# A fused scan, MLP, gated recurrence and expert kernel on eight cores: input steps of later chunks and two weight products taken later in TensorE's order

**Profile.** How to read it: one execution, slowest core, us unless ns; L and a number is a source line. 1 busy time by engine, 2 the same in 40 slices (tenths; PEclk the granted TensorE clock), 3 DMA queues, 4 the chain that set the end, 5 groups by cost and what they waited for, 6 DMA issues and landing times.

```text
span 257.3 us, 4589 instructions; the slowest of 8 cores (240.7 to 257.3 us)
## 1 busy us (share of the span) xinstructions
PE 233.2 (91%) x1170; PEld 192.5 (75%) x1170; DVE 176.6 (69%) x355; ACT 182.7 (71%) x442; POOL 127.1 (49%) x175
## 2 busy tenths in 40 slices
...
GB/s 152 215 163 76 252 158 6 24 64 48 222 178 3 141 164 27 84 0 41 126 0 1 166 1 0 1 4 0 0 3 0 0 0 3 1 0 0 4 0 82
DMA packets 6057, 15.49 MB, mean 60 GB/s; under 512 B 848, under 2 KB 2704, under 8 KB 6032
## 3 DMA queue, kind: packets, MB, share of 16 engines
...
## 4 chain that ended last, share of the span: by engine, by line
PE 76%; DVE 6%; issue 6%; ACT 5%; POOL 3%; DMA 2%; DVEq 0%; POOLq 0%; ACTq 0%
PE bank L523 55%; PE bank L627 11%; PE bank L622 3%; DVE state L1118 2%; DVE prod L1126 2%; DMA V<-in_vecs 2%; PE bank L584 2%; POOL state L966 2%; PE bank L535 1%; PE bank L660 1%; ACT xn L732 1%; PE bank L642 1%; PE bank L605 1%; ACT xn L739 1%; PE bank L569 1%
## 5 line engine op out<-in xcount | busy, mean ns | idle before, releaser
L966 POOL TENSOR_TENSOR state<-du,b_sb 128x512 f32<-128x512 f32 x64 | 81.1, 1280 | 9.9 <-DVE prod L1126 8.2
L1118 DVE TENSOR_TENSOR_SCAN state<-bank,carry,state 128x256 f32<-128x256 f32 x96 | 67.0, 735 | 0.0
L842 ACT ACTIVATE bank<-delta,neg_a 128x256 f32<-128x256 f32 x128 | 55.6, 471 | 5.3 <-DVE state L1118 4.6
L1126 DVE TENSOR_TENSOR prod<-state,bank 128x512 f32<-128x512 f32 x64 | 43.3, 676 | 13.3 <-PE bank L622 12.3
L627 PE MATMUL bank<-C,prod 128*128 128x128 f32 x256 | 42.4, 310 | 0.0
L976 POOL TENSOR_TENSOR root<-ssq,minus_half 128x2 f32<-128x2 f32 x20 | 14.0, 703 | 57.3 <-ACT xn L732 57.3
L627 PEld LDWEIGHTS bank<-C,prod 128*128 128x128 f32 x256 | 35.8, 160 | 3.1 <-issue 0.8
L728 ACT ACT_TABLE_LOAD x28 | 35.9, 1283 | 2.6 <-issue 2.1
L523 PE MATMUL bank<-h,H 128*128 128x256 f32 x128 | 34.3, 423 | 0.0
L523 PE MATMUL bank<-g,H 128*128 128x256 f32 x128 | 33.9, 419 | 0.0
L523 PEld LDWEIGHTS bank<-h,H 128*128 128x128 f32 x128 | 26.3, 214 | 4.6 <-issue 0.8
(11 more groups left out here) (140 smaller groups left out, 335.9 us busy)
## 6 DMA issues: line engine op xcount, KB each, us to landing
...
```

What stands on the lines that cost most here:

```text
L842: nc.scalar.activation(da_of(k, d), delta[:, d, t0:t0 + T], ACT.Exp, scale=neg_a[:, d * NS + n:d * NS + n + 1]).then_inc(mine(step), 1)
L966: last = nc.gpsimd.tensor_tensor(state[:, k % RING, :, 0:T], du[:, :, t0:t0 + T], b_sb[:, g % SLOTS, None, i * T:(i + 1) * T].to_broadcast ...
L1118: last = nc.vector.tensor_tensor_scan(tile, da_of(k, d), tile, carry[:, n, d:d + 1] if c else 0.0, ALU.mult, ALU.add)
L1126: last = nc.vector.tensor_tensor(prod[:, k % PRODS, :, 0:T], state[:, k % RING, :, 0:T], c_of(k)[:, None, :].to_broadcast([P, ND, T]), ALU ...
```

**Timings so far.**

- time, median of three: 259.73 us
- the profiled execution's own time: 259.23 us
- span of the slowest core in it: 257.3 us
- spans of the eight cores: 257.2, 257.3, 243.3, 241.6, 241.5, 242.0, 240.7, 243.8 us
- granted TensorE clock of cores 0 and 1, and of the others: 0.870; 0.965 to 0.986
- busy: TensorE, VectorE, ScalarE, GpSimd: 233.2, 176.6, 182.7, 127.1 us
- mean of one scan (256 columns) and of one product (512): 735 ns, 676 ns

**Task.**

```python
# block 0, first half: a selective state-space scan
h  = layernorm(x) * (1 + ca) + sa
xs, z = split(h @ W_in.T)                  # 256 + 256 channels
u  = silu(causal_conv(xs, 4 taps))
d_in, B, C = split(u @ W_x.T)              # 256, 16, 16
delta = softplus(d_in @ W_dt.T + b_dt)
state = state * exp(delta * A) + delta * B_t * u     # for each of 1024 steps, 16 states per channel
y  = (sum_n state * C_t + u * D) * silu(z)
x  = x + ga * layernorm(y @ W_out.T + h)
# block 0, second half: MLP 128 -> 512 -> 512 -> 512 -> 128 with per-channel scales
h  = layernorm(x) * (1 + cb) + sb
h  = silu(h @ w1) * (h @ w2); h = gelu(h @ h1); h = gelu(h @ h2)
x  = x + gb * (h @ w3)
# block 1, first half: a gated linear recurrence over 16 heads
xp = layernorm((layernorm(x) * (1 + ca) + sa) @ W_in.T)
alpha, beta = sigmoid(xp @ W_gate.T)       # h_t = tanh(eig) * alpha_t * h_(t-1) + beta_t * xp_t
x  = x + ga * (h_all @ W_out.T)
# block 1, second half: top 2 of 8 experts of rank 64
h  = layernorm(x) * (1 + cb) + sb
x  = x + gb * sum_top2(gate * gelu(h @ W1[e]) @ W2[e])
```

**Change tried.** No step is added or removed; only the orders change, and the banks of steps. On TensorE the output fold, the ten modulation columns and the input steps of the third and fourth chunk now come behind the first ticks, and `bc.0` comes ahead of `dt.0.0` and `dt.0.1`. The lists of the other engines and of the DMA queue are new as well. Beginning and end of P, the beginnings of A, V and G, and all of D:

```diff
--- before
+++ after
 ORDERS = {
     "P": """
-icen.0@5 wcf.0@6 wcf.1@7 modp@5 itr.0@6 dtf.0@7 dtf.1@6 conv.0.0@7 conv.0.1@6 z.0.0@7 dt.0.0@6 dt.0.1@7 bc.0@5
-outf@6 icen.2@7 icen.1@5 mod2@6 icen.3@7 c.0 itr.1@5 y0.0 itr.2@6 conv.1.0@5 itr.3@6 conv.1.1 z.1.0@6 c.1 ys.0
-conv.2.0@7 c.2 z.2.0@6 c.3 z.3.0@5 conv.2.1 c.4 ys.1 ys.3 c.5 bc.1@6 c.6 ys.2 dt.1.0@5 ys.5 dt.1.1 c.7
-conv.3.0@6 conv.3.1 c.8 ys.7 ys.4 c.9 bc.2@5 c.10 dt.2.0@7 ys.9 ys.6 c.11 ys.8 c.12 dt.2.1 c.13 ys.11 c.14 ys.12
-dt.3.0@6 c.15 ys.10 ys.14 ys.13 ys.15 c.16 dt.3.1 turn.0@7 y0.1 c.17 cen.0.0@7 c.18 ys.17 ys.16 bc.3@6 c.19
-tr.0.0@7 ys.18 c.20 cen.0.1@7 c.21 ys.20 c.22 ys.19 ys.21 c.23 tr.0.1@7 ys.22 gate.0.2@7 c.24 gate.0.3 up.0.2@6
-c.25 ys.23 c.26 gate.0.0@5 ys.25 gate.0.1 up.0.3 c.27 c.28 up.0.0@7 up.0.1 ys.24 c.29 ys.27 ys.26 c.30 ys.29
-ys.28 h1.0.2@7 c.31 h1.0.3 ys.30 c.32 ys.31 h1.0.0@6 turn.1@7 y0.2 ys.32 c.33 h1.0.1 c.34 cen.1.0@7 c.35 ys.34
...
-turn.3@4 cen.0.4@5 cen.1.3@3 cen.3.0@4 h2.2.0@7 h2.2.2@0 tr.3.0@4 tr.0.4@3 tr.1.3@5 cen.3.1@4 h2.2.3 e1.0.0@5
-tr.3.1@4 gts.1@3 lg.0@4 up.3.0@2 gate.3.0@6 up.3.1 gate.3.1 gate.3.2@4 up.3.2@3 gate.3.3 up.3.3 h2.2.1 h1.3.2@3
-h1.3.0@4 h1.3.3 h1.3.1 down.2@0 ao.1@4 h2.3.2@3 h2.3.0@0 cen.2.2@4 h2.3.1 h2.3.3 cen.1.4@4 tr.2.2@0 down.3@3
-cen.2.3@0 tr.1.4@4 cen.3.2@3 sw.0@5 lg.1@4 e1.0.1@7 tr.3.2@3 tr.2.3@0 cen.3.3@3 gts.2@0 e1.1.1@7 tr.3.3@3
-e1.1.0@0 gts.3@3 ao.2@7 cen.2.4@7 cb.0@0 ao.3@3 tr.2.4@7 sw.1@5 cen.3.4@3 lg.2@7 e1.2.1@4 tr.3.4@3 e1.2.0@4
-lg.3@3 e1.3.1@0 sw.2@4 e1.3.0@3 cb.1@7 sw.3@3 cb.2@4 cb.3@3
+icen.0@5 wcf.0@6 itr.0@5 modp@7 wcf.1@6 conv.0.0@5 conv.0.1@6 dtf.0@7 bc.0@6 icen.1@7 dtf.1@5 z.0.0@6 dt.0.1@5
+itr.1@7 dt.0.0@6 conv.1.0@7 conv.1.1 c.0 z.1.0@6 c.1 c.2 dt.1.0@6 dt.1.1 y0.0 c.3 ys.2 ys.1 ys.0 c.4 bc.1@6 c.5
+ys.3 c.6 c.7 ys.4 icen.2@6 c.8 outf@7 c.9 ys.7 icen.3@5 ys.5 c.10 ys.6 itr.2@6 mod2@7 c.11 z.2.0@6 ys.8 c.12
+ys.9 ys.11 c.13 ys.10 conv.2.0@6 ys.13 c.14 conv.2.1 c.15 ys.12 ys.14 ys.15 bc.2@6 c.16 dt.2.0@7 c.17 dt.2.1
+c.18 turn.0@6 cen.0.0@6 y0.1 c.19 ys.18 c.20 ys.19 ys.16 ys.17 itr.3@7 c.21 tr.0.0@6 conv.3.0@7 c.22 cen.0.1@6
+z.3.0@5 c.23 conv.3.1 tr.0.1@6 c.24 ys.22 ys.20 gate.0.0@6 gate.0.1 c.25 ys.21 c.26 ys.23 ys.24 c.27 ys.25
+up.0.0@6 up.0.2@5 c.28 up.0.1 gate.0.2@7 ys.26 c.29 ys.28 up.0.3 gate.0.3 c.30 bc.3@6 ys.29 c.31 ys.27 dt.3.0@7
+ys.30 ys.31 dt.3.1 c.32 turn.1@5 c.33 y0.2 h1.0.2@6 cen.1.0@5 h1.0.3 c.34 h1.0.0@7 ys.32 tr.1.0@5 c.35 ys.33
+ys.34 c.36 h1.0.1 c.37 cen.1.1@5 ys.36 ys.35 c.38 h2.0.0@7 c.39 h2.0.2@6 tr.1.1@5 h2.0.1 c.40 h2.0.3 c.41 ys.37
...
+gate.3.0@4 gate.3.2@7 up.3.0@0 gate.3.1 gate.3.3 up.3.2@2 up.3.1 up.3.3 tr.1.3@4 h2.2.1 gts.1@2 h1.3.2@4
+h1.3.0@6 h1.3.3 h1.3.1 down.2@4 h2.3.0@6 cen.2.2@4 h2.3.2@2 h2.3.1 tr.2.2@4 h2.3.3 cen.2.3@4 ao.1@6 down.3@2
+cen.1.4@6 cen.3.2@2 tr.2.3@4 e1.0.0@3 tr.1.4@6 tr.3.2@2 lg.1@6 cen.3.3@2 gts.2@4 e1.1.0@6 tr.3.3@2 gts.3@2
+sw.0@6 ao.2@4 e1.0.1@2 cen.2.4@4 e1.1.1@0 ao.3@3 tr.2.4@4 sw.1@7 cen.3.4@3 lg.2@4 e1.2.0@0 e1.2.1@6 tr.3.4@3
+cb.0@0 lg.3@3 e1.3.0@6 e1.3.1@7 sw.2@3 cb.1@6 sw.3@7 cb.2@3 cb.3@7
 """,
     "A": """
-nega isq.0 cond wconv.1 imod.0 u.0.0 u.0.1 zs.0.0 sexp.0 bcf.0 sln.0 bch.0 da.2.0 isq.2 isq.1 bcm.0 skip.0.1
-inrm.2 da.1.1 skip.0.0 inrm.1 isq.3 da.0.1 da.0.0 imod.1 inrm.3 da.2.1 da.1.0 imod.2 imod.3 da.3.0 da.3.1 u.1
...
+cond isq.0 imod.0 wconv.1 nega u.0.0 u.0.1 bcf.0 bch.0 isq.1 inrm.1 zs.0.0 bcm.0 sexp.0 sln.0 imod.1 da.2.1
+da.1.0 da.1.1 da.0.1 da.2.0 da.0.0 u.1 zs.1.0 skip.0.0 da.3.0 da.3.1 da.4.1 da.4.0 da.5.0 da.5.1 da.6.1 skip.0.1
...
 """,
     "V": """
-cdiag.0 nega2 cdiag.1 inrm.0 wconv.0 vin wdtx.0 wdtx.1 clip.0.0 clip.0.1 del.0.0 del.0.1 bcr.0 woutc du.0 bcl.0
-vprep sc.0.0 sc.0.1 sc.1.0 prod.0 sc.1.1 sc.2.0 sc.3.0 prod.1 sc.3.1 sc.2.1 prod.2 sc.4.0 prod.3 sc.4.1 sc.5.0
...
+cdiag.0 cdiag.1 inrm.0 wconv.0 vin nega2 wdtx.0 bcr.0 wdtx.1 clip.0.1 bcl.0 clip.0.0 del.0.1 del.0.0 du.0 sc.0.0
+sc.0.1 sc.1.0 prod.0 sc.1.1 sc.2.0 prod.1 sc.2.1 sc.3.0 prod.2 sc.3.1 sc.4.0 sc.5.0 sc.4.1 sc.5.1 sc.6.0 prod.3
...
 """,
     "G": """
-selc ipow.0 ipow.2 ipow.1 ipow.3 dbu.0 dbu.1 dbu.2 dbu.3 dbu.4 car.17 car.16 lb.0 dbu.6 car.19 car.18 dbu.5
-car.20 dbu.8 car.21 dbu.7 car.22 dbu.9 dbu.11 dbu.10 bcr.1 car.25 car.24 car.23 dbu.12 dbu.13 del.1 car.26
...
+selc ipow.0 ipow.1 dbu.0 dbu.1 dbu.2 car.16 dbu.3 dbu.5 dbu.4 car.18 car.19 car.17 dbu.6 car.20 dbu.7 car.21
+dbu.8 dbu.9 dbu.10 del.1 car.22 car.23 dbu.11 dbu.12 car.24 car.25 bcr.1 car.26 ipow.2 dbu.13 dbu.14 dbu.15
...
 """,
     "D": """
-x.1 x.2 w.2 w.0 wm x.3 bout.0 w.3 b.0 b.2 b.1 w.6 b.3 bout.1 b.4 b.6 b.5 w.7 b.7 w.1 bout.2 w.5 b.9 b.8 w.4 b.10
-bout.3 b.11 b.13 b.12 b.15 b.14 st.1 st.2 st.0 st.3
+x.2 wm x.3 x.1 w.4 w.1 bout.0 b.0 w.0 b.1 b.2 b.3 w.2 bout.1 b.5 b.4 b.6 bout.2 w.3 b.8 b.7 b.9 w.7 b.11 b.10
+x.2 wm x.3 x.1 w.4 w.1 bout.0 b.0 w.0 b.1 b.2 b.3 w.2 bout.1 b.5 b.4 b.6 bout.2 w.3 b.8 b.7 b.9 w.7 b.11 b.10
+w.6 bout.3 w.5 b.13 b.12 b.14 b.15 st.1 st.2 st.0 st.3
 """
 }
 
```

More of the change, by code:

```diff
@@ L91 @@
-tr.0.0@7 ys.18 c.20 cen.0.1@7 c.21 ys.20 c.22 ys.19 ys.21 c.23 tr.0.1@7 ys.22 gate.0.2@7 c.24 gate.0.3 up.0.2@6
-c.25 ys.23 c.26 gate.0.0@5 ys.25 gate.0.1 up.0.3 c.27 c.28 up.0.0@7 up.0.1 ys.24 c.29 ys.27 ys.26 c.30 ys.29
-ys.28 h1.0.2@7 c.31 h1.0.3 ys.30 c.32 ys.31 h1.0.0@6 turn.1@7 y0.2 ys.32 c.33 h1.0.1 c.34 cen.1.0@7 c.35 ys.34
-h2.0.0@6 c.36 h2.0.1 c.37 ys.33 h2.0.2@5 c.38 tr.1.0@7 h2.0.3 c.39 cen.1.1@7 ys.35 ys.36 c.40 down.0@5 ys.38
-ys.37 c.41 cen.0.2@5 c.42 ys.41 tr.1.1@7 c.43 ys.42 ys.39 gate.1.0@7 tr.0.2@5 c.44 ys.40 gate.1.2@6 gate.1.1
@@ L96 @@
[L96 to L100, removed]
@@ new lines @@
+ys.39 ys.41 c.42 down.0@6 ys.38 c.43 gate.1.2@7 gate.1.0@6 gate.1.3 c.44 cen.0.2@5 ys.42 gate.1.1 up.1.2@7 c.45
+ys.40 ys.44 ys.43 up.1.3 c.46 up.1.0@5 tr.0.2@6 up.1.1 c.47 ys.46 ys.45 cen.0.3@7 h1.1.0@5 c.48 h1.1.2@6
+tr.0.3@7 ys.47 c.49 h1.1.3 turn.2@7 y0.3 c.50 h1.1.1 c.51 cen.2.0@7 c.52 gts.0@5 ys.48 ys.50 c.53 h2.1.2@6 c.54
+ys.49 h2.1.0@5 c.55 h2.1.3 ys.51 c.56 tr.2.0@7 h2.1.1 ys.52 cen.2.1@7 ys.55 c.57 down.1@5 ys.53 ys.54 c.58
+tr.2.1@7 ao.0@6 ys.57 gate.2.0@7 c.59 gate.2.2@5 gate.2.1 gate.2.3 c.60 ys.56 up.2.2@1 up.2.0@7 up.2.3 up.2.1
@@ new lines @@
+cen.1.2@5 ys.58 ys.60 c.61 ys.59 h1.2.0@7 c.62 h1.2.1 c.63 ys.62 ys.61 ys.63 tr.1.2@6 cen.0.4@3 turn.3@4
+h1.2.2@6 cen.3.0@4 h1.2.3 tr.0.4@3 cen.1.3@7 tr.3.0@4 lg.0@3 cen.3.1@4 h2.2.0@6 h2.2.2@3 tr.3.1@4 h2.2.3
+gate.3.0@4 gate.3.2@7 up.3.0@0 gate.3.1 gate.3.3 up.3.2@2 up.3.1 up.3.3 tr.1.3@4 h2.2.1 gts.1@2 h1.3.2@4
+h1.3.0@6 h1.3.3 h1.3.1 down.2@4 h2.3.0@6 cen.2.2@4 h2.3.2@2 h2.3.1 tr.2.2@4 h2.3.3 cen.2.3@4 ao.1@6 down.3@2
+cen.1.4@6 cen.3.2@2 tr.2.3@4 e1.0.0@3 tr.1.4@6 tr.3.2@2 lg.1@6 cen.3.3@2 gts.2@4 e1.1.0@6 tr.3.3@2 gts.3@2
@@ L107 @@
+sw.0@6 ao.2@4 e1.0.1@2 cen.2.4@4 e1.1.1@0 ao.3@3 tr.2.4@4 sw.1@7 cen.3.4@3 lg.2@4 e1.2.0@0 e1.2.1@6 tr.3.4@3
+cb.0@0 lg.3@3 e1.3.0@6 e1.3.1@7 sw.2@3 cb.1@6 sw.3@7 cb.2@3 cb.3@7
 """,
     "A": """
-nega isq.0 cond wconv.1 imod.0 u.0.0 u.0.1 zs.0.0 sexp.0 bcf.0 sln.0 bch.0 da.2.0 isq.2 isq.1 bcm.0 skip.0.1
-inrm.2 da.1.1 skip.0.0 inrm.1 isq.3 da.0.1 da.0.0 imod.1 inrm.3 da.2.1 da.1.0 imod.2 imod.3 da.3.0 da.3.1 u.1
-zs.1.0 da.4.1 da.4.0 da.5.1 da.5.0 da.6.0 da.6.1 zs.2.0 u.2 zs.3.0 da.7.1 da.7.0 da.9.0 da.9.1 bcf.1 da.8.0
@@ L112 @@
[L112 to L126, removed]
@@ L127 @@
-sq.3.4 eg.2.1 m4.3 tt.2 eg.2.0 tt.3 eg.3.0 eg.3.1
+cond isq.0 imod.0 wconv.1 nega u.0.0 u.0.1 bcf.0 bch.0 isq.1 inrm.1 zs.0.0 bcm.0 sexp.0 sln.0 imod.1 da.2.1
+da.1.0 da.1.1 da.0.1 da.2.0 da.0.0 u.1 zs.1.0 skip.0.0 da.3.0 da.3.1 da.4.1 da.4.0 da.5.0 da.5.1 da.6.1 skip.0.1
+da.6.0 ra.1 da.7.1 da.8.1 da.8.0 da.7.0 da.9.1 da.9.0 sexp.1 sln.1 bcf.1 da.10.0 bch.1 da.10.1 skip.1.1 da.12.1
+da.11.0 da.12.0 isq.2 da.11.1 da.13.1 bcm.1 inrm.2 da.13.0 da.15.0 imod.2 isq.3 da.14.0 skip.1.0 da.14.1 da.15.1
@@ new lines @@
+zs.2.0 da.17.0 da.18.1 da.16.1 da.18.0 da.17.1 inrm.3 da.16.0 u.2 da.19.1 bcf.2 da.20.1 da.20.0 da.19.0 ra.2
+ygc.0 bch.2 da.21.1 da.22.0 sexp.2 da.22.1 sq.0.0 da.21.0 da.23.1 da.23.0 nrm.0.0 sln.2 imod.3 da.24.0 da.24.1
+da.25.1 da.25.0 da.26.0 sq.0.1 bcm.2 da.26.1 da.27.0 da.28.0 da.27.1 nrm.0.1 m1.0 da.28.1 da.29.0 da.29.1
+da.30.1 da.30.0 si.0.0 skip.2.0 zs.3.0 u.3 da.31.0 da.31.1 da.32.0 da.32.1 da.33.1 da.33.0 si.0.1 bcf.3 da.34.1
+da.35.1 da.35.0 skip.2.1 da.34.0 ra.3 bch.3 ygc.1 sexp.3 da.36.1 sln.3 da.36.0 da.37.0 da.37.1 da.38.1 sq.1.0
@@ new lines @@
+bcm.3 da.38.0 da.39.0 nrm.1.0 da.39.1 da.40.0 da.40.1 da.41.0 da.41.1 g1.0.1 g1.0.0 sq.1.1 da.43.0 nrm.1.1
+da.43.1 da.44.1 da.42.1 da.42.0 da.44.0 m1.1 da.46.0 g2.0.0 g2.0.1 da.46.1 da.45.0 da.47.0 da.47.1 da.45.1
+si.1.1 sq.0.2 si.1.0 nrm.0.2 da.50.0 m2.0 da.48.1 da.49.1 da.49.0 da.48.0 skip.3.0 sq.0.3 da.50.1 nrm.0.3
+skip.3.1 da.51.1 xp.0 da.52.1 da.51.0 da.52.0 da.53.1 da.53.0 ygc.2 g1.1.1 g1.1.0 da.54.0 da.54.1 da.56.0
+da.55.0 da.55.1 th.0 da.56.1 sq.2.0 al.0 da.57.0 da.57.1 nrm.2.0 da.58.0 ash.0 da.58.1 da.59.1 da.59.0 g2.1.1
@@ L128 @@
```

(30 more changed lines are left out.)

11 lines of the change are left out of this document (8 added, 3 removed).

**Outcome.** The edit saved 5.0% of the run time.

The changed kernel took 253.75 us, the median of four runs (246.44 to 262.12), against 259.76 us for the kernel before (259.34 to 259.82). The ratio given for the undisturbed runs is 0.9495, with a 95% interval of 0.9468 to 0.9523. This ratio can't be read without the clock: the profiled execution of the kernel before (259.23 us) had two cores at a lower granted clock and its four timed executions took as long, while the two runs of the changed kernel that the ratio rests on (246.59 and 246.44 us) had all eight cores at the higher one.

The account below looks back on a forecast made before the run. VectorE was taken to bound the kernel from 70 to 100 us, TensorE from 100 to 120. Of 5.8 us of TensorE holes, 4 filled less about 1 given back leaves 3 off 259.7: 256.7 us, range 253.5 to 260.8.

Parts of the forecast that it names:

- The prediction's rival: New tail and chunk four's later steps open waits of 1 to 2 us each on TensorE: 261 us; chance of slower 0.25.
- The first scan starts 1 to 2 us earlier: VectorE's first scan, at 30.73 us before after waiting for GpSimd's product, was to start 1 to 2 us earlier.
- VectorE's stream is 3 to 4 us ahead when the rest steps begin: Earlier first scan plus about 2 us less waiting in the ticks behind it puts VectorE 3 to 4 us ahead.
- 4 of 5.8 us of holes are filled, 1 us is given back: Moved work fills 4 of TensorE's 5.8 us idle from 70 to 100 us; about 1 us lost before the first tick.
- The tail as it is: The part behind the last tick, though reordered, was taken as unchanged, with filler around its largest gap in both orders.
- The gap of 3.36 us: Largest gap in the tail, read as one in which nothing visible is waited for; no gain or loss was counted.

**Why the prediction was wrong.**

- **The main cause of the 5% is the granted clock of the slowest core, and not less work or waiting by the new order.** In the profiled execution of the kernel before, two cores had a mean clock of 0.870 (0.81 for most of 36 to 198 us) and spans of 257 us, while the six others took 241 to 244 us. Run again unchanged, it took 246.1 us in the one execution of nineteen in which all eight clocks were high, which is what the changed kernel took in such executions (246.4, 246.6 and 247.6 us). With low cores the changed kernel takes 260 to 262 us. So one and the same kernel differs by 13 to 14 us between the two, which is all of the 13 us of the ratio. Whether the order changes how often all clocks are high is open: 3 of 12 executions with the new order, 1 of 30 with the old.
- **The number missed because its base did.** The prediction took 3 us off 259.7 us, as if the clock of that profile belonged to the kernel, and gave 253.5 to 260.8 us as the range. The spans of the six cores at the high clock stood in the table of the profile before and were not used: they say that the same program ends some 14 us earlier at the other clock. The recorded median, 253.75 us, lies in the range by chance: it stands between two groups of runs and describes neither, and the ratio times 259.8 us is 246.6 us.
- **At the same clock the sign was wrong as well.** Forecast was 3 us faster; on one chip, a core at the high clock (mean over 0.95) takes 244.5 us in the mean against 242.0 before, and one at the low clock (0.85 to 0.88) 259.1 against 256.8. The prediction's rival, 261 us because new waits in the tail and behind the fourth chunk's later steps eat the gain, had the sign, and its number is the time of the changed kernel with low cores. Its place was wrong: TensorE's idle time grew between 26 and 66 us and shrank from 66 to 100 us and in the tail.
- **"The first scan starts 1 to 2 us earlier": the direction held, the size was more.** It starts at 27.2 us in place of 31.1, in the mean of the cores at the high clock.
- **"VectorE's stream is 3 to 4 us ahead when the rest steps begin": this failed, and it is the step on which the gain hung.** VectorE's gating product that ends the first chunk starts at 66.2 us against 65.7. The moved work came back inside that chunk: the two products and most of the third chunk's input steps start between 44 and 62 us. VectorE's copies of the products (15 small operations and one copy) now stand among its scans; it waited for a matmul of C up to 2.0 us at 55 us, where the cores at the high clock had no such wait before; and TensorE, full again from 50 us, worked at a granted clock of 0.75 (50 to 55 us) and 0.66 (55 to 60 us), partly at the 1.2 GHz level, after it had been idle for 4.5 of the 10 us from 35 us. How the loss of the lead divides between these three is not shown by a run.
- **"4 of 5.8 us of holes are filled, 1 us is given back": both terms were mis-sized, and they change the sign.** From 66 to 100 us TensorE's idle time fell by 0.9 us (7.5 to 6.5) on one core at the high clock; from 26 to 66 us it grew by 4.1 us (3.7 to 7.8). On low cores it is 1.5 to 3.4 us filled (5.0 to 6.9 before, 3.5 after) and 3.9 to 4.5 given back (1.7 to 2.4 before, 6.2 after). Work taken out of the first ticks left a hole in a stretch in which VectorE was full (4.96 to 5.00 of each 5 us from 35 us), and little of it reached the hole it was meant for.
- **"The tail as it is": it was not.** From the last gating product to the end it takes 72.5 us against 71.4. Not because of waits: TensorE idles 7.5 us there against 8.1, but two steps that the old list had done before now stand behind the last tick, and TensorE is busy for 65.2 us against 63.3. The gap of 3.36 us, "in which nothing visible is waited for", was GpSimd waiting 3.40 us for ScalarE while TensorE was busy for 3.13 us. It is gone from every core with the new tail, and the tail is no shorter for it.
- **What the deferral of the two weight products does by itself depends on the other lists.** Put back ahead of the first tick in the changed kernel, they cost 4.5 us (249.0 against 244.5 us on a core at the high clock), since the first scan then starts at 31.4 us. Deferred alone in the kernel before, they cost 6.2 us (248.1 against 241.9): the first scan does not move, and where they land TensorE waits 1.95 us for VectorE's copies and VectorE 1.36 and 2.74 us for TensorE. Part of both costs may be the bank and the place that each run gave them; no other was measured. The input steps of the third and fourth chunk and the new lists of the other engines were not tried alone, so how the 2.5 us divide between them and the new tail is read from the profiles and not shown by a run. Joining the old lists up to the last tick with the new tail took 248.6 us on a core at the high clock, the reverse 245.7 us, both worse than either kernel.
